# Layer 0 of a four-layer graph network moves into the phase that searches its edges

**Trace summary.** One profiled execution on the slowest core, in us unless ns is written; L12 is line 12 of the kernel. 1 busy time (PEld: TensorE's weight loads), 2 busy tenths in 40 slices (PEclk: granted clock), 3 DMA queues, 4 the chain that ended last, 5 costly groups with the idle time before them and its releaser, 6 DMA issues. The chain is left out here.

```text
span 4322.8 us, 63867 instructions
## 1 busy us (share of the span) xinstructions
PE 3218.4 (74%) x10630; PEld 1850.3 (43%) x10631; DVE 2900.0 (67%) x7814; ACT 1429.6 (33%) x3786; POOL 2690.5 (62%) x2876
## 2 busy tenths in 40 slices
PE   3099997777777777657777777774687888788887
PEld 2074443344444444334444444442454444344433
DVE  9676663666666666667888778878735555555555
ACT  0223332222222222267777777774430000000000
POOL 0440313777777777677777777772037777777776
PEclk9999998877788787867767676776887767776777
DMA  2323443333333333344444444441033333333333
GB/s 76 102 76 144 166 158 131 111 111 111 110 112 111 111 111 110 94 140 132 137 137 136 132 137 135 131 135 39 7 103 111 110 111 110 111 111 111 110 109 99
DMA packets 202042, 490.70 MB, mean 114 GB/s; under 512 B 53598, under 2 KB 93650, under 8 KB 201898
## 3 DMA queue, kind: packets, MB, share of 16 engines
q0 software_dynamic: 133616, 366.39, 30.1%
q1 hardware_dynamic: 68282, 122.91, 8.1%
HBM read 408.30 MB, written 86.13 MB: 114 GB/s over the span
## 5 line engine op out<-in xcount | busy, mean ns | idle before, releaser
L1722 DVE TENSOR_TENSOR b_sums<-b_sums,a_ps 128x256 f32 x1764 | 741.2, 420 | 557.9 <-PE a_ps L1729 536.2
L1688 POOL DMA_INDIRECT Hh<-rel_t,a_r_idx x882 | 838.6, 951 | 324.9 <-issue 235.2
L1688 POOL DMA_INDIRECT a_G<-m_t,a_r_idx x882 | 835.7, 948 | 329.2 <-issue 245.8
L1288 POOL DMA_INDIRECT Hh<-z_t,at_r_idx x882 | 836.6, 949 | 275.8 <-issue 251.1
L1729 PE MATMUL a_ps<-a_G,a_S 128*128 128x256 f32 x1764 | 800.8, 562 | 217.4 <-DVE a_S L1714 79.6
L1729 PE MATMUL a_ps<-Hh,a_S 128*128 128x256 f32 x1764 | 697.3, 496 | 305.2 <-issue 132.7
L1602 PE MATMUL at_ps<-Hh,at_S 128*128 128x260 f32 x1764 | 771.9, 564 | 170.9 <-DVE b_sums L1432 98.9
L1729 PEld LDWEIGHTS a_ps<-a_G,a_S 128*128 128x128 f32 x1764 | 377.4, 258 | 612.9 <-DVE a_S L1714 275.7
L1729 PEld LDWEIGHTS a_ps<-Hh,a_S 128*128 128x128 f32 x1764 | 338.7, 229 | 614.5 <-issue 275.2
L1602 PEld LDWEIGHTS at_ps<-Hh,at_S 128*128 128x128 f32 x1764 | 369.8, 258 | 328.7 <-DVE Hh L1422 109.7
L1432 DVE TENSOR_TENSOR b_sums<-b_sums,at_ps 128x260 f32 x882 | 373.2, 423 | 121.8 <-DVE b_sums L1432 45.8
(11 more groups left out here) (368 smaller groups left out, 3715.2 us busy)
## 6 DMA issues: line engine op xcount, KB each, us to landing
rel_t<-t_o SPq DMA_DIRECT2D x98, 512.0 KB, 2.6
at_drow<-item_ldst_d SPq DMA_DIRECT2D x49, 576.0 KB
Hh<-rel_t,a_r_idx POOLq DMA_INDIRECT x882, 2.8
Hh<-z_t,at_r_idx POOLq DMA_INDIRECT x882
a_G<-m_t,a_r_idx POOLq DMA_INDIRECT x882, 2.8
z_t<-a_o SPq DMA_DIRECT2D x49, 132.0 KB, 1.9
h_d<-Hh SPq DMA_DIRECT2D x5, 1280.0 KB, 5.4
m_t<-m_o SPq DMA_DIRECT2D x50, 128.0 KB, 1.7
```

What stands on the lines that cost most here:

```text
L1288: pool.indirect_dma_start(out=G[:, b, k, :], out_offset=None, in_=env["z_t"][:, :], in_offset=bass.IndirectOffsetOnAxis(ap=r_idx[:, b, k:k ...
L1688: pool.indirect_dma_start(out=self.G[:, k, :], out_offset=None, in_=self.table[:, :], in_offset=bass.IndirectOffsetOnAxis(ap=self.r_idx[:, ...
L1722: v.tensor_tensor(to, to, self.ps[k % NS][:, :], ALU.add).then_inc(self.added, 1)
```

**Timings so far.**

- median of 3 runs: 4324.63 us
- the profiled execution: 4324.63 us, its span 4322.8 us
- busy over the span: TensorE, VectorE, ScalarE, GpSimd: 74%, 67%, 33%, 62%
- mean granted TensorE clock, share of full speed: 0.787
- TensorE clock by fortieths of the span (108 us each), in tenths: 9999997878877788787867767676776887767776
- stores of normalised rows, `h_d<-Hh`: 5 of 1280 KB, median 5.4 us from issue to landing

**Reference program.**

```python
def _L0_gnn_ref(x, edge_index, W, b):
    dst, src = (edge_index[0], edge_index[1])
    agg = jnp.zeros_like(x).at[dst].set(x[src])
    h = jnp.concatenate((x, agg), axis=-1)
    return h @ W.T + b
...
edge_index = jnp.stack([src, dst])
h = jnp.maximum(_layernorm(x, axis=-1), 0.0)
x = x + _L0_gnn_ref(h, edge_index, L0_gnn_W, L0_gnn_b)
h = jnp.maximum(_layernorm(x, axis=-1), 0.0)
x = x + _L1_gnn_ref(h, edge_index, edge_type_8, L1_gnn_W_rel, ...)
...
```

**Modification.**

`layer0` goes away as a phase. Inside `last_edges`, ScalarE makes the statistics of `x` (sums, then squares) during the 28 search steps, VectorE finishes them at steps 17 and 25, and the normalised rows and their stores follow. While GpSimd gathers packed chunks, TensorE multiplies each tile's own rows by their half of the weights (the bias goes in as three bfloat16 parts) and ScalarE writes the products over `Hh`. GpSimd then gathers the neighbours' rows into 14 slots as `last_dst` is ready by batch, TensorE multiplies them by the other half, and VectorE adds both halves to `X`. The weights are loaded into scratch of the search, behind `ready`. All of it is straight-line code over 49 tiles. In the diff, the body of `layer0`, and declarations of semaphores are left out.

```diff
@@ -114,7 +114,6 @@
         with Sums(env, "r0", D) as _:
...
             last_edges(env)
-        layer0(env)
         with Sums(env, "b1"):
...
             layer1_sums(env)
@@ -164,6 +163,8 @@
 NCOL = GR * KC
...
 LB = 7
+AG = 14
+STEP_MEANS, STEP_SCALES = 17, 25
 def last_edges(env):
@@ -181,6 +182,9 @@
         nlo, scale = ph.sb("nlo", [P, P], BF16), ph.sb("scale", [P, KC, 2], BF16)
...
         base = ph.sb("base", [P, GR])
+        total, nmean, squares, std = (ph.sb(n, [P, NT]) for n in ("total", "nmean", "squares", "first_std"))
+        bias, parts = ph.sb("bias", [1, D]), ph.sb("parts", [1, 3, D], BF16)
+        bias3, one = ph.sb("bias3", [3, D], BF16), ph.sb("one", [3, P], BF16)
         T, none, num = ph.sb("T", [P, NT]), ph.sb("none", [P, NT]), ph.sb("num", [P, NT])
...
         ends = Hh[:, :, :].rearrange("p t d -> p (t d)")
@@ -204,13 +208,30 @@
         hit = scratch(KC * NT).bitcast(BF16).rearrange("p (b k t) -> p b k t", b=2, k=KC)
...
         pp = [ph.ps(f"pp{i}", [P, 512]) for i in range(banks)]
+        psO = [ph.ps(f"psO{i}", [P, 512]) for i in range(2)]
+        pw = ph.ps("pw", [P, 512])
+        at[0] = 5 * LB * P
+        ag = scratch(AG * D).rearrange("p (k d) -> p k d", d=D)
+        wn, wT = scratch(4 * D).rearrange("p (a d) -> p a d", a=2), scratch(4 * D).rearrange("p (k d) -> p k d", k=4)
+        rowsT = scratch(4 * P).rearrange("p (u k q) -> p u k q", u=2, k=2)
+        res = scratch(2 * D).rearrange("p (u d) -> p u d", u=2)
         ld, rd, unit, link, cst, cv, tr, dv, cols = (ph.sem(n) for n in (
...
         eq, lo_s, hi_s, mm = (ph.sem(n) for n in ("equal", "lo_ready", "hi_ready", "sums"))
...
         gat = [ph.sem(f"gathered{i}") for i in range(2)]
...
         batches = [(a, min(a + LB, RT)) for a in range(0, RT, LB)]
...
         with nc.Block() as block:
@@ -243,11 +264,24 @@
                     sp.dma_start(pack[a * CH:b * CH].rearrange("(p f) -> p f", f=CH), di[a:b, :]).then_inc(kept, 16)
...
                     .then_inc(kept, 16)
+                sp.dma_start(bias[:, :], A["L0_gnn_b"].rearrange("(a n) -> a n", a=1)).then_inc(bl, 16)
                 for c in range(0, NT, 10):
...
                                  Hh[:, c:c + 10, :]).then_inc(put, 16)
+                sp.wait_ge(ready, 1)
+                sp.dma_start(wn, A["L0_gnn_W"].rearrange("(a p) d -> p a d", p=P)).then_inc(wl, 16)
+                sp.wait_ge(split, 1)
+                for q in range(3):
+                    sp.dma_start(bias3[q:q + 1, :], parts[:, q, :]).then_inc(wl, 16)
                 sp.wait_ge(put, 80)
+                sp.wait_ge(added, 2 * R)
+                for r in range(R):
+                    sp.dma_start(relation_weights(env)[:, :, r * D:(r + 1) * D],
+                                 A["L1_gnn_W_rel"][r, :, :].rearrange("(k p) o -> p k o", p=P)).then_inc(next_w, 16)
+                sp.wait_ge(next_w, 16 * R)
             @block.gpsimd
             def _(pool):
@@ -273,6 +307,14 @@
                         pool.indirect_dma_start(out=pk[:, n % 2, t - a, :], out_offset=None, in_=env["pack_d"][:, :],
...
                             .then_inc(gat[n % 2], 16)
+                pool.wait_ge(put, 80)
+                for n, (a, b) in enumerate(batches):
+                    pool.wait_ge(last, n + 1)
+                    for t in range(a, b):
+                        wait(pool, turned, t - AG + 1)
+                        pool.indirect_dma_start(out=ag[:, t % AG, :], out_offset=None, in_=env["h_d"][:, :],
+                                                in_offset=bass.IndirectOffsetOnAxis(
+                                                    ap=env["last_dst"][:, t:t + 1], axis=0)).then_inc(gs[t % AG], 16)
             @block.vector
             def _(v):
@@ -327,10 +369,28 @@
                     chain(v.tensor_scalar(di, di, 13, None, ALU.logical_shift_left))
                     v.tensor_tensor(di, di, si, ALU.bitwise_or).then_inc(packed, 1)
+                def bias_parts():
+                    v.wait_ge(bl, 16)
+                    chain(v.memset(one[:, :], 1.0))
+                    for q in range(3):
+                        chain(v.tensor_copy(parts[:, q, :], bias[:, :]))
+                        chain(v.tensor_tensor(bias[:, :], bias[:, :], parts[:, q, :], ALU.subtract))
+                    v.sem_inc(split, 1)
                 for j in range(GR):
...
                         pack()
+                    if j == 8:
+                        bias_parts()
+                    if j == STEP_MEANS:
+                        v.wait_ge(totals, NT)
+                        v.tensor_scalar(nmean[:, :], total[:, :], -1.0 / D, None, ALU.mult).then_inc(means, 1)
+                    if j == STEP_SCALES:
+                        v.wait_ge(spreads, 1)
+                        chain(v.reciprocal(env["rstd"][:, :], std[:, :]))
+                        v.tensor_tensor(env["nmr"][:, :], nmean[:, :], env["rstd"][:, :], ALU.mult).then_inc(scales, 1)
                     if j % GB == 2 and j > GB:
...
                 chunks(banks - 1)
@@ -351,28 +411,65 @@
                                                      scalar=env["node"][:, t:t + 1], in1=pd_[:, t - a, :],
...
                     chain(v.tensor_reduce(num[:, a:b], pm[:, 0:w, :], AX.X, ALU.max))
+                    chain(v.tensor_tensor(num[:, a:b], num[:, a:b], none[:, a:b], ALU.max))
+                    v.tensor_copy(env["last_dst"][:, a:b], num[:, a:b]).then_inc(last, 1)
+                def add_rows(t):
+                    u, x = t % 2, tile_of(X, t)
+                    v.wait_ge(products, t + 1)
+                    chain(v.tensor_tensor(res[:, u, :], psO[u][:, 0:D], tile_of(Hh, t), ALU.add))
+                    v.tensor_tensor(x, x, res[:, u, :], ALU.add).then_inc(added, 1)
+                    v.wait_ge(added, t + 1)
+                    v.bn_stats(tile_of(env["stats"], t), x).then_inc(st1, 1)
                 chain(v.memset(num[:, :], 0.0))
-                v.wait_ge(xl, 80)
-                done = 0
+                chain(v.memset(env["stats"][:, RT, :], 0.0))
+                for k in range(2):
+                    v.wait_ge(wt, k + 1)
+                    v.tensor_copy(wT[:, :, k * P:(k + 1) * P], pw[:, :].rearrange("p (k q) -> p k q", q=P))\
+                        .then_inc(wc, 1)
                 for n, (a, b) in enumerate(batches):
-                    for t in range(done, min(NT, done + (20 if n == 0 else 10))):
-                        v.bn_stats(tile_of(env["stats"], t), tile_of(X, t)).then_inc(st, 1)
-                        done = t + 1
-                    if n == 4:
-                        v.wait_ge(st, NT)
-                        sc.dve(v)
                     find(n, a, b)
-                chain(v.tensor_tensor(num[:, :], num[:, :], none[:, :], ALU.max))
-                chain(v.tensor_copy(env["last_dst"][:, :], num[:, :]))
+                for t in range(RT):
+                    add_rows(t)
+                v.wait_ge(st1, RT)
+                sc1.dve(v)
             @block.scalar
...
                 act.wait_ge(cst, CONST + 1)
-                sc.act(act)
+                act.wait_ge(xl, 80)
                 act.wait_ge(kept, 64)
                 for t in range(NT):
+                    act.activation(tile_of(Hh, t), tile_of(X, t), ACT.Copy, accum_out=total[:, t:t + 1]).then_inc(totals, 1)
+                act.wait_ge(means, 1)
+                for t in range(NT):
+                    act.activation(tile_of(Hh, t), tile_of(X, t), ACT.Square, bias=nmean[:, t:t + 1],
+                                   accum_out=squares[:, t:t + 1]).then_inc(squared, 1)
+                act.wait_ge(squared, NT)
+                act.activation(std[:, :], squares[:, :], ACT.Sqrt, bias=env["eps_c"][:, 0:1], scale=1.0 / D)\
+                    .then_inc(spreads, 1)
+                act.wait_ge(scales, 1)
+                for t in range(NT):
                     normed(env, act, tile_of(Hh, t), t).then_inc(hn, 1)
+                def own_copy(t):
+                    act.wait_ge(own_turned, t + 1)
+                    wait(act, own_products, t - 1)
+                    act.copy(flat(rowsT[:, t % 2, :, :]), pt[t % 2][:, 0:D]).then_inc(own_copied, 1)
+                own_copy(0)
+                act.wait_ge(put, 80)
+                for t in range(RT):
+                    if t + 1 < RT:
+                        own_copy(t + 1)
+                    act.wait_ge(own_products, t + 1)
+                    act.copy(tile_of(Hh, t), psO[t % 2][:, 0:D]).then_inc(own_done, 1)
+                for t in range(RT):
+                    act.wait_ge(turned, t + 1)
+                    wait(act, products, t - 1)
+                    act.copy(flat(rowsT[:, t % 2, :, :]), pt[t % 2][:, 0:D]).then_inc(copied, 1)
+                sc1.act(act)
             @block.tensor
             def _(pe):
@@ -392,6 +489,52 @@
                     last.then_inc(mm, 1)
+                pe.wait_ge(wl, 64)
+                for a in range(2):
```

(53 more changed lines are left out.)

**After the run.** Change in run time: -1.0%.

| | before | after |
|---|---|---|
| median | 4324.57 us (4 runs, 4324.15 to 4326.37) | 4281.07 us (4 runs, 4277.81 to 4285.38) |
| the profiled execution, its span | 4324.63 us, 4322.8 us | 4285.38 us, 4283.6 us |
| mean granted TensorE clock | 0.787 | 0.783 |
| first instruction behind layer 0's barrier | 342.98 us | 300.33 us |
| from there to the end of the span | 3979.8 us | 3983.3 us |

The ratio is 0.9899, 95% interval 0.9882 to 0.9916: 43.5 us less, by the medians. The forecast was 32.6 us less. The whole gain stands ahead of `layer1_tables`, which begins 42.65 us earlier; the phases behind it take the same time but for a few microseconds that go up in this execution (the profiled execution is the longest of the four).

A forecast was written before the change was run, and what follows sets the result against it. Layer 0, 135 us behind the gather-bound search, was taken as bound by TensorE. Own rows to 230 us plus 74 us end it at 304 us, not 339.48: some 35 us off, 2 us back, 4292 us, range 4278 to 4312.

The forecast's parts named there:

- 96.2 us of products plus 32.3 us of transposes: Old layer 0: TensorE's products and transposes make 128.5 us of its 135 us, so TensorE bounds it, VectorE close behind.
- Its halves for one tile, 0.96 and 0.32 us: Own rows on TensorE: half of each product and transpose costs 0.96 + 0.32 us a tile, before a short bias product.
- ScalarE's two statistics passes fit into the search: In the search: both passes fit, so normalised rows begin near 120 us and end near 146 us.
- VectorE's wait for the weights: In the search: holds packed gathers some 7 us; the search ends near 212 us, still under the own rows.
- The own rows at 1.5 us a tile, 73 us, to 230 us: TensorE under the packed gathers: from about 157 us, 49 tiles at about 1.5 us take 73 us, to 230 us.
- the pace of the second half: Behind the own rows: VectorE's additions and statistics, 1.5 us a tile with hand-overs, above TensorE's 1.3 us; 74 us.
- the forecast of 304 us: End of layer 0: own rows to 230 us, then 74 us paced by VectorE; scales stood at 339.48 us before.
- The 2 us given back by a lower clock: Phases behind layer 0: otherwise untouched, with 2 us allowed back for a lower TensorE clock there.
- The rival, a tile of own rows at the old 2.5 us: TensorE-ScalarE hand-overs: own rows end at 280 us, neighbours' at 354 us, kernel about 4340 us; slower overall had chance 0.05.

**Why the prediction was right, and which term was off.**

- **The main cause.** The kernel gains because half of layer 0 now lies under work that was there anyway: TensorE multiplies the nodes' own rows from 157.35 to 233.41 us while GpSimd and VectorE find the last edges until 210.91 us. With the own rows held back until the last edge was found, and nothing else changed, the kernel took 4336.45 us, 0.21% more than the kernel before, where the change as it is takes 1.01% less. The first values of the next layer norm's scales, at the end of layer 0, moved by 53.5 us, about as far as TensorE was held (54.4 us).
- **The sum of the gain.** Layer 0 ends 42.9 us earlier (296.57 for 339.48 us). The search ends 7.0 us later (210.91 for 203.94 us), and what is left behind the search is 85.7 us instead of 135.5 us. The work itself did not shrink: the two halves take 76.1 + 61.3 us, with 1.9 us between them, where the old phase took 125.5 us from its first turned weights, 10 us behind the search. Of the 139.2 us, 53.6 us lie ahead of the search's end. The forecast read the old phase as 96.2 us of products plus 32.3 us of transposes, 128.5 us; these records overlap, and TensorE was busy for 118.4 us of the 125.5 us. Its halves for one tile, 0.96 and 0.32 us, came out all the same: 0.97 and 0.31 us from start to start.
- **That ScalarE's two statistics passes fit into the search** was right, and the gain hangs on it. They ran from 44.51 to 111.65 us with no wait of VectorE for them, and the rows began at 120.31 us (forecast 120 us). It was ScalarE that waited, 22.4 us for the means that VectorE makes at search step 17 and 7.0 us for the scales at step 25: the rows' start is set by the steps that were chosen, not by ScalarE's work. With the statistics made on VectorE between the batches again, the rows began at 185.09 us, their last store held the first own write-back until 215.28 us, and the kernel took 4338.35 us.
- **That VectorE's wait for the weights would hold the packed gathers by 7 us without costing that time** was right in size: 7.24 us, and the search ended at 210.91 us (forecast 212 us). But the late loads cost something in another place: they also start the own rows late. TensorE waited 25.1 us before it turned the weights, and what landed last were the bias parts, issued behind the weights and the five stores. With the bias parts loaded ahead of the stores and the weights ahead of the third, layer 0 ended 6.8 us earlier; there the gathers of neighbours' rows waited 13.8 us for TensorE and TensorE not for them, so it was the own rows' start that counted and not the search's end.
- **The own rows at 1.5 us a tile, 73 us, to 230 us** came out at 1.49 us a tile in the steady part (0.21 us of it for the bias product) and 76 us in all, to 233.4 us. The 3 us are mostly the first two tiles: their products took 2.08 and 1.52 us instead of 1.13 us, 1.3 us of it, and their transposes and bias products were longer too.
- **The step that failed is the pace of the second half: two additions and the statistics on VectorE, "with hand-overs 1.5 us" a tile, 74 us.** Measured: 1.25 us a tile, 61.3 us. VectorE does set this pace, as forecast: without the 49 statistics a tile took 1.09 us and VectorE waited for TensorE. But its three instructions of 0.41, 0.43 and 0.43 us follow each other within 0.04 us, and the next tile's addition starts 0.34 us after the statistics began, so nothing is to be added for hand-overs. The kernel before did have a gap there: an addition that ended at 338.87 us and its statistics at 339.02 us, 0.15 us apart. There it was looped code with a semaphore instruction between the two; which of these made the gap, no run shows. The 0.25 us a tile of the difference, 49 times, were 12 us too many. With the 3.4 us of the own rows against it and the 1.9 us between the halves, which the forecast had left out, layer 0 ended 7.4 us ahead of the forecast of 304 us.
- **The 2 us given back by a lower clock** can't be seen. The phases behind layer 0 took 3979.8 us before and 3983.3 us after in the profiled executions, and 3976.0, 3977.7 and 3978.6 us in three variants; by the medians of all runs the kernel gained 43.5 us, 0.9 us more than the start of the next phase moved in the traces (42.65 us).
- **The rival, a tile of own rows at the old 2.5 us and a kernel of 4340 us,** did not come: TensorE's records fill 75.7 of the 76.06 us, so the two hand-overs to ScalarE cost next to nothing with two buffers for each.

**What to carry to other kernels.**

Where a phase waits for gathers, as here, TensorE may be idle for that time, but it can be given only work whose inputs are there when the gathers start. So look first for what makes those inputs early (here two passes on an idle ScalarE, without which the whole gain was gone), and then split the layer into the half that depends on the gather and the half that doesn't. When a stage is bound by a run of short VectorE instructions, size it by the distance between starts in a trace of code of the same form, and not by durations plus an allowance: here 1.25 us a tile for records that sum to 1.27 us. A load that is issued behind big stores can delay all that waits for it, here by 6.8 us at the end of layer 0: ask of every small transfer whether it can be issued ahead of them.

**What the runs showed of the hardware.**

- The first products after an idle TensorE are slow: four products of a tile took 2.08 us against 1.13 us later, 1.84 times as long, although the granted clock reads 1.00, the upper of its two levels (1.2 and 2.4 GHz), over both. It was so at the start of the own rows in the kernel after (the first tile 2.08 us, the second 1.52 us), where TensorE had no record from 129.4 us until it turned the weights at 154.5 us. With the weights and bias parts loaded earlier it was so for the first four tiles (2.08 us each, the fifth 1.56 us), the second of them behind a wait of 3.02 us for ScalarE; with the own rows held back until the last edge was found, for the first tile alone (2.08 us, the second 1.13 us). The Trainium skill, "TensorE: Matmul & The Clock Gate", section "What's actually happening", lists 1.2 GHz for an idle and 2.4 GHz for a busy TensorE; the durations here go with that, the granted clock of the profile doesn't show it.
- A sum over a row seems to cost ScalarE no time of its own here: the squares with their sums followed each other every 0.49 us, as the normalisations without one did (24.68 us for 50), though each sum has a record of 0.19 us beside it. No run makes the squares without the sums.
- Where nothing held it, GpSimd issued one gather of 128 rows every 1.25 us in the kernel after, whether a row was 512 bytes (packed chunks) or 1 KB (neighbours' rows).
